# A four-layer kernel on one core: the step phase of its state-space layer unrolled, with two sets of banks and its tables loaded earlier

**Trace summary.** How to read it: one execution, slowest core, us unless ns; L and a number is a source line. 1 busy time by engine, 2 the same in 40 slices (tenths; PEclk the granted TensorE clock), 3 DMA queues, 4 the chain that set the end, 5 groups by cost and what they waited for, 6 DMA issues and landing times. The chain is left out here.

```text
span 2060.8 us, 44154 instructions
## 1 busy us (share of the span) xinstructions
PE 1772.5 (86%) x16556; PEld 1348.5 (65%) x16556; DVE 1240.7 (60%) x3036; ACT 879.8 (43%) x1538; POOL 475.4 (23%) x428
## 2 busy tenths in 40 slices
PE   6999999999998875999996566667889999998886
PEld 5888888888886663777774122223457777777775
DVE  0034443444444564644444889997198888889975
ACT  4533323333333333444443554453255555555652
POOL 1223332334336006800000276663000000000000
PEclk9999999999999986999998788889899999999998
DMA  2000000000003006323321000000322121212111
GB/s 87 18 2 23 23 19 4 23 23 23 11 12 105 0 0 180 91 87 87 93 87 42 0 1 0 0 0 0 117 84 84 44 84 43 85 43 85 49 79 42
DMA packets 55494, 96.82 MB, mean 47 GB/s; under 512 B 11424, under 2 KB 38176, under 8 KB 52776
## 3 DMA queue, kind: packets, MB, share of 16 engines
q1 hardware_dynamic: 55260, 94.95, 14.4%
q10 hardware_dynamic: 108, 0.15, 0.0%
HBM read 92.57 MB, written 2.51 MB: 46 GB/s over the span
## 5 line engine op out<-in xcount | busy, mean ns | idle before, releaser
L1359 POOL TENSOR_TENSOR sc_sb_bx<-sc_sb_dtx,sc_sb_bs 128x1024 f32<-128x1024 f32 x64 | 150.7, 2355 | 84.0 <-DVE sc_sb_h L1371 70.3
L1833 ACT ACTIVATE re_sb_z<-re_ps_misc 128x512 bf16<-128x512 f32 x192 | 105.8, 593 | 136.3 <-PE re_ps_misc L1647 93.5
L1371 DVE TENSOR_TENSOR_SCAN sc_sb_h<-sc_ps_a,sc_sb_bx 128x512 f32<-128x512 f32 x128 | 150.4, 1207 | 20.8 <-ACT sc_ps_a L1349 20.8
L544 POOL TENSOR_TENSOR g_sb_squares_sum<-g_sb_squares_sum,at_sb_qT 128x512 f32<-128x512 f32 x64 | 81.8, 1278 | 310.2 <-ACT at_sb_qT L475 310.2
L1075 DVE TENSOR_TENSOR mo_sb_gated<-mo_sb_hidden,mo_sb_gate 128x512 f32<-128x512 f32 x100 | 72.5, 725 | 131.5 <-ACT mo_sb_hidden L1045 131.0
L1045 ACT ACTIVATE mo_sb_hidden<-mo_ps_h,mo_sb_b 128x512 f32<-128x512 f32 x100 | 68.8, 688 | 162.2 <-PE mo_ps_h L1003 161.9
L1292 PE MATMUL sc_ps_y<-sc_sb_hc,all_sb_ident 128*128 128x512 f32 x256 | 126.8, 627 | 0.0
L1734 PE MATMUL re_ps_out<-re_sb_up,re_sb_W 128*128 128x256 f32 x512 | 121.1, 381 | 0.9 <-ACT re_sb_W L1818 0.9
L506 DVE COPY at_sb_state<-at_ps_state_sum 128x128 f32<-128x128 f32 x64 | 18.6, 290 | 168.9 <-PE at_ps_state_sum L420 168.9
L1734 PEld LDWEIGHTS re_ps_out<-re_sb_up,re_sb_W 128*128 128x128 f32 x512 | 95.7, 190 | 18.6 <-issue 4.5
L515 DVE SCALAR_TENSOR_TENSOR g_sb_gated<-at_ps_out,at_sb_nw,g_sb_gated 128x512 f32 x64 | 48.1, 751 | 94.3 <-ACT at_sb_qT L475 94.3
(11 more groups left out here) (252 smaller groups left out, 4921.5 us busy)
## 6 DMA issues: line engine op xcount, KB each, us to landing
re_sb_b_all<-re_b SPq DMA_DIRECT2D x16, 2048.0 KB, 8.4
mo_sb_gate<-mo_gates SPq DMA_DIRECT2D x36, 256.0 KB, 3.3
mo_sb_w<-in_w_dram SPq DMA_DIRECT2D x10, 640.0 KB, 9.7
at_sb_w<-in_qkv_w_dram SPq DMA_DIRECT2D x18, 256.0 KB, 3.0
mo_sb_gate<-mo_gates SPq DMA_DIRECT2D x20, 192.0 KB, 2.8
mo_sb_gate<-mo_gates SPq DMA_DIRECT2D x16, 224.0 KB, 3.0
at_sb_tbl<-in_decay_dram SPq DMA_DIRECT2D x18, 193.5 KB, 2.3
mo_sb_gate<-mo_gates SPq DMA_DIRECT2D x20, 160.0 KB, 2.7
```

Of the source, the lines that this page charges most:

```text
L544: nc.gpsimd.tensor_tensor(part, part, qT[n][:, :], ALU.add).then_inc(summed, 1)
L1359: nc.gpsimd.tensor_tensor(bx[g % BXS][:, :, :], dtx[:, :, tokens(g)], bs[g % BSS][:, :].unsqueeze(1).broadcast_to([P, KD, BLK]), ALU.mult) ...
L1371: nc.vector.tensor_tensor_scan(h[g % 2][:, d, :], a[g % 2][d][:, :], bx[g % BXS][:, d, :], 0.0, ALU.mult, ALU.add).then_inc(scanned, 1)
L1833: nc.scalar.activation(z[:, n, :, 4 * j:4 * j + 4, :], misc[j % 2][:, :].rearrange("p (r a t) -> p a r t", r=4, a=2), ACT.Copy).then_inc(S ...
```

**Old kernel.**

| what | us |
|---|---|
| median of 3 runs | 2061.4 (2059.46 to 2062.37) |
| the profiled execution, its own time | 2062.64 |
| its span in the trace | 2060.8 |
| experts' section, 801 to 1108 | 307 |
| layer norm, 1108 to 1121.5 | 13.5 |
| step phase, 1121.5 to 1185.8 | 64.3 |
| scan and its residual, 1185.8 to about 1440 | 254 |

**Computes.**

```python
def _L1_attn_ref(x, W_xproj, b_xproj, W_dt, b_dt, A_log):
    ...
    proj = x @ W_xproj.T + b_xproj
    dt_r, Bm, Cm = jnp.split(proj, [dr, dr + n], axis=-1)     # 128, 16, 16
    dt = jax.nn.softplus(dt_r @ W_dt.T + b_dt)
    A = -jnp.exp(A_log)
    dA = jnp.exp(jnp.einsum('bld,dn->bldn', dt, A))
    dBX = jnp.einsum('bld,bln,bld->bldn', dt, Bm, x)
    ...
    _, h = jax.lax.associative_scan(comb, (dA, dBX), axis=1)
    y = jnp.einsum('bldn,bln->bld', h, Cm)
    return y
```

**Change tried.**

1. The seven tables of the step phase get space that lasts from the experts to the scan (`step_tables`), and SP loads them in the experts' section, between `b1` and the first gate rows.
2. The step phase is written out for its 4 blocks, with two sets of banks and tiles that blocks use in turn. PE makes the `rank` and `bc` products of block i+1 ahead of the `dt` products of block i.
3. `positive` moves from DVE to ACT, as a Relu of the same bank.
4. The three bf16 parts of `bc` are made in place, four DVE instructions instead of seven.
5. The Ln of two blocks stand together, after the Exp of the second.
6. POOL makes `dtx` in the step phase for block 0 alone, both halves in one instruction, and for the later blocks in the middle of the scan of the block before.

```diff
             def _(sp):
                 sp.dma_start(b1[:, :], D["b1"]).then_inc(small_loaded, 16)
+                load_step_tables(sp, M, D)
                 with sp.Fori(0, NBLK) as i:
...
+def load_step_tables(sp, M, D):
+    for to, of in ((M.wx[:, :, :], D["wx"].rearrange("(k p) r -> p k r", p=P)), (M.wdt[:, :], D["wdt"]),
...
+        sp.dma_start(to, of).then_inc(M.step_loaded, 16)
...
             def _(pe):
...
+                pe.wait_ge(M.step_loaded, LOADED)
+                low_rank(0)
+                for i in range(NBLK):
+                    if i + 1 < NBLK:
+                        low_rank(i + 1)
+                    pe.wait_ge(rank_ready, i + 1)
+                    if i >= 2:
+                        pe.wait_ge(size_ready, (i - 1) * KD)
+                        pe.wait_ge(positive_ready, (i - 1) * KD)
                     for d in range(KD):
-                        nc.tensor.matmul(ps_dt[d][:, :], wdt[:, d * P:(d + 1) * P], rank[:, :],
+                        nc.tensor.matmul(ps_dt[i % 2][d][:, :], M.wdt[:, d * P:(d + 1) * P], rank[i % 2][:, :],
                                          start=True, stop=True).then_inc(dt_product, 1)
...
             def _(act):
...
+                def sizes(i):
+                    if i >= 2:
+                        act.wait_ge(dt_ready, (i - 1) * KD)
                     for d in range(KD):
                         act.wait_ge(dt_product, i * KD + d + 1)
-                        nc.scalar.activation(size[d][:, :], ps_dt[d][:, :], ACT.Abs, bias=bdt[:, d:d + 1]
+                        nc.scalar.activation(size[i % 2][:, d, :], ps_dt[i % 2][d][:, :], ACT.Abs, bias=M.bdt[:, d:d + 1]
                                              ).then_inc(size_ready, 1)
+                        nc.scalar.activation(positive[i % 2][:, d, :], ps_dt[i % 2][d][:, :], ACT.Relu,
+                                             bias=M.bdt[:, d:d + 1]).then_inc(positive_ready, 1)
...
+                from_rank(0)
+                for i in range(NBLK):
+                    if i + 1 < NBLK:
+                        from_rank(i + 1)
+                    sizes(i)
+                    powers(i)
+                    if i % 2:
+                        logs(i - 1)
+                        logs(i)
...
             def _(dve):
...
+                for i in range(NBLK):
+                    keep(i)
+                    losses(i)
+                    if i % 2:
+                        steps(i - 1)
+                        steps(i)
 
             @block.gpsimd
             def _(pool):
-                with pool.Fori(0, NBLK) as i:
...
+                pool.wait_ge(dt_ready, KD)
+                nc.gpsimd.tensor_tensor(dtx[:, :, block_of(0)], dt[:, :, block_of(0)], M.xT[:, :, block_of(0)], ALU.mult)
...
                 for g in range(LANES):
+                    if g % STATES == STATES // 2 and g + STATES < LANES:
+                        later = tokens(g + STATES)
+                        nc.gpsimd.tensor_tensor(dtx[:, :, later], dt[:, :, later], M.xT[:, :, later], ALU.mult
+                                                ).then_inc(dtx_ready, 1)
```

More of the change, by code:

```diff
@@ L1094, in state_rows @@
     return t.reshape(PARTS * BC, BC * P).astype(np.uint16) * ONE_BITS
-def step_phase(nc, M, D, dt, dtx, bc_parts, decay):
-    with scope(nc, "dt") as s:
[L1100 to L1122, removed]
-        a_step = s.sem("a_step")
[L1124 to L1133, removed]
-        with nc.Block() as block:
[L1135 to L1141, removed]
@@ L1178, in _, with powers, logs @@
+                def powers(i):
                     for d in range(KD):
                         act.wait_ge(size_ready, i * KD + d + 1)
-                        act.wait_ge(dt_step, last_step(i, d, 3))
-                        nc.scalar.activation(e[d][:, :], size[d][:, :], ACT.Exp, scale=-1.0).then_inc(e_ready, 1)
+                        nc.scalar.activation(e[i % 2][:, d, :], size[i % 2][:, d, :], ACT.Exp, scale=-1.0
+                                             ).then_inc(e_ready, 1)
+                def logs(i):
@@ new lines, in losses @@
+                def losses(i):
+                    for d in range(KD):
+                        dve.wait_ge(e_ready, i * KD + d + 1)
+                        nc.vector.tensor_scalar(one_e[:, d, :], e[i % 2][:, d, :], 1.0, None, ALU.add
+                                                ).then_inc(one_ready, 1)
+                    for d in range(KD):
+                        dve.wait_ge(one_ready, i * KD + d + 1)
+                        nc.vector.scalar_tensor_tensor(lost[i % 2][:, d, :], one_e[:, d, :], 1.0, e[i % 2][:, d, :],
+                                                       ALU.subtract, ALU.subtract).then_inc(lost_ready, 1)
@@ new lines, in steps @@
+                def steps(i):
+                    for d in range(KD):
+                        dve.wait_ge(log_ready, i * KD + d + 1)
+                        dve.wait_ge(lost_ready, i * KD + d + 1)
+                        nc.vector.tensor_tensor(log[i % 2][:, d, :], log[i % 2][:, d, :], lost[i % 2][:, d, :],
+                                                ALU.subtract).then_inc(exact_ready, 1)
+                    for d in range(KD):
+                        dve.wait_ge(positive_ready, i * KD + d + 1)
+                        dve.wait_ge(exact_ready, i * KD + d + 1)
+                        nc.vector.tensor_tensor(dt[:, d, block_of(i)], log[i % 2][:, d, :], positive[i % 2][:, d, :],
+                                                ALU.add).then_inc(dt_ready, 1)
```

140 lines of the change are left out of this document (75 added, 65 removed).

**Predicted.** The step phase was taken as bound by a chain of waits, PE waiting 15.0 us for `positive`. Step -23.4 and experts +2.6 sum to -20.8; from the 2061.4 median that gives 2040.6 us, range 2035.5 to 2046.5.

**Effect.** Run time went down by 1.2%.

The changed kernel takes 2037.4 us (median of 4 runs, 2034.2 to 2038.8), the kernel before 2061.9 on the same chip: ratio 0.9881, 95% interval 0.9864 to 0.9898. In a second comparison the pair gave 2036.6 and 2060.9, ratio 0.9878 (0.9862 to 0.9895). The forecast was 2040.6 with a range of 2035.5 to 2046.5.

A forecast was written before the change was run, and what follows sets the result against it.

The forecast's parts named there:

- The tables' wait: Head of the step phase: the 8.0 us wait for table loads is gone, its work charged to the experts' section.
- PE and its clock: Step phase: PE passes every 0.43 us at full clock; 16 passes precede the first `dt` product, results ready at 1129.7.
- rival 2: Head of the step phase: PE's clock is low, costing 2.5 to 6.9 us, total 2043 to 2047.5; chance 0.14.
- ACT: Step phase: instructions 0.58 us apart, first `e` at 1132.7, a table load of 1.28, first `log` at 1140.4.
- DVE: Step phase: DVE sets the end; `keep` 2.5, `losses` 2.2, `steps` 2.55 us a block, second pair 14.5, end at 1162.1.
- POOL's `dtx` in the way of DVE: Step phase: block 0's `dtx` on POOL holds DVE up by 2.2 us, bounds 0 and 2.4.
- The scan: Scan: three `dtx` of 2.36 us added to POOL's queue cost 0, as 4.3 us are spare; without that cover 7.
- The experts' head: Start of the experts' section: gate rows queue behind seven table transfers, 2.6 us more; bounds 0 and 5.
- rival 1: Experts' section: table transfers run side by side with gate rows and cost nothing, total 2038.0; chance 0.13.
- the prediction's bound of 5: Experts' section: upper cost of 5 us if the longer pause drops TensorE to 1.2 GHz for about 5 us.
- The rest of the program at zero: Stages outside step and experts, retrieval among them: predicted change 0.
- The step's term: Step phase: 23.4 us less, the scan's first PE work at 1162.4 in place of 1185.83; bounds 21.4 and 25.6.

**Why the prediction was right, step by step.**

**The tables' wait.** Right: no DMA wait is left in the step phase.

**PE and its clock.** Right, and rival 2 was wrong: after a pause of 0.98 us TensorE is at 2.4 GHz from the first product on. The first `size` starts 8.0 us after PE's start; the layout had 7.9.

**ACT.** Right: first `e` 10.9 us after the start in the layout, 10.9 measured (1138.0 + 0.6 for the first of two); the first `log` at 18.6 in both. The table load took 1.28 with the logarithm behind it at once, so the 2.66 with a drain of the Trainium skill (ScalarE: Activation LUTs, What ACT_TABLE_LOAD costs) does not hold here. That ACT's loads are partly hidden is shown by the kernel with four more of them: 1.1 us for 5.1.

**DVE.** The mechanism was right, the size off. The first pair ended at 25.7 after the start (layout 25.8, with the 2.2 for `dtx`). The second pair was laid out as 14.5 us and took 13.0 (1153.4 to 1166.4). The pitches of 0.72 and 0.82 from the earlier trace rows hold a wait for the instruction ahead; in `losses` and `steps`, with two halves in turn, another instruction stands between, and every one starts about 0.60 after the last: 1.87 us for `losses` where 2.2 was laid out, 2.4 for `steps` where 2.55 was. `keep`, whose instructions do wait for each other, took 2.23 for 2.5, as its pitches were 0.71 and 0.61 where the layout had 0.82 and 0.72. Together this is most of the difference between -23.4 and -25.2.

**POOL's `dtx` in the way of DVE.** Right: 2.2 taken, 2.15 measured as the pair's stretch (3.44 - 1.29), and 2.1 when it was moved away. The DVE operation beside it reads two tiles in SBUF. The Trainium skill (SBUF — State Buffer, SBUF: two separate sides) says that such an operation and a POOL operation that reads SBUF exclude each other for the whole instruction, and the rows agree: DVE's second operation ends 0.55 after POOL's.

**The scan.** Right: 240.65 to 240.8 us.

**The experts' head.** The transfers queue in order, so rival 1 was wrong, and the first `acc` product is 2.2 us later (10.9 to 13.1 after `b1`, means of two executions), against 2.6. But the section lost 5.0. The place in the queue is 1.9 of it (309.0 against 307.1). Another 1.8 are left when the tables stand behind the gate rows and TensorE's clock is low as long as in the first execution of the kernel before (305.3 to 307.1): the slower matmuls with the tables' tiles allocated, 1.6 in three blocks and 0.2 in the first, which have no term in the prediction. The rest, a little over 1, goes with the clock at the section's head, which differs between executions of one kernel (305.3, and 303.1 in two with the same experts' code). That the longer pause makes the clock fall, the prediction's bound of 5, is not shown, as the clock falls with the old pause too. The step that failed is the experts' term of +2.6: it was worked out at the head alone, and what the tables' tiles cost the rest of the section was put at nothing.

**The rest of the program at zero.** Wrong: the retrieval gained 5.2 between these executions. The old program's stage took 616.5, 610.8 and 613.4 (mean 613.6); seven executions with the changed kernel's TensorE program took 603.1 to 610.0 (mean 607.0). The kernel before gets the same 607.1 by 66 idle instructions alone. So some 6 us of the 24 come from where the new, unrolled step program puts the borders of TensorE's program, and nothing of what the change is about. The pauses are only part of it (with 128 increments 5.5 of the 7.2 us above the changed kernel's second execution); where the rest lies in the stage is open.

So the total came out 3.2 us under the forecast: 1.8 more from the step, 2.4 lost again in the experts, 5.2 never foreseen, against 1.5 by chance ahead of `b1`. The step's term was right by its mechanism; that the total lay so near the forecast is in part luck, since the other misses have both signs. Whether making the three parts of `bc` in place pays was not tried alone; it is within the 14.8 us of the new step phase, of which the pairs are 1.1, `positive` on ACT 1.7 and the second `ps_dt` banks 0.

**What to carry to other kernels.**

Lay the new order out engine by engine, but take an operation's pitch from a place where independent work stands between dependent instructions if the new order has it so. Small tables loaded early cost what stands behind them in their queue: issue them after the transfers that are awaited first. And compare kernels stage by stage: a change of a program's length can move an untouched stage by more than the change itself is worth, so give idle instructions a try before a gain of under 0.5% is credited to an edit.

**What the runs showed of the hardware.**

- TensorE's program arrives in packets of 16 KB on an instruction queue; beside copies of 2 MB, TensorE paused 0.7 to 3.0 us at two to nine of some 20 such packets in each execution. By 128 instructions more a stage of 607 us took 10 longer, by 256 more it took as long as without. The Trainium skill (Runtime: NRT & Kernel Launch, Instruction fetch mechanics) calls the cost of such a border mostly hidden; here it was not always, beside large copies.
- A semaphore increment on TensorE's queue took 0.15 us (37.66 for 256).
- Matmuls of the same code took 396 ns for 394 when other tiles were allocated ahead of theirs: 1.6 us in 222, alike in eleven executions. The reason is open.
